# Sixteen feed-forward jobs of a mixture of experts: gates spread by DMA through HBM instead of by matmuls, silu and scan input in PSUM

## The chip, the cores and the metric

One NeuronCore of a Trainium2 chip runs the whole program. The time is device microseconds of one execution; lower is better. The kernel before took 817.22 us (median of 3 runs, 817.19 to 818.22). Engines are named as in the profile: PE is TensorE's matmul and PEld its weight load, DVE is VectorE, ACT is ScalarE, POOL is GpSimd, SP is SyncE, which here only issues DMAs.

## The reference

Input X is 8 x 512 x 128 (batch, token, feature), all in fp32. Four blocks follow each other, each as x = x + block(layernorm(x)):

```python
# 1 attention: rotary Q and K, softmax(Q K^T) * 0.9^|n-m|, times V (128 wide)
# 2 mixture of experts (ffn)
probs = softmax(xf @ router_w + router_b)              # 64 experts
tw, ti = top_k(probs, 8); tw = tw / sum(tw)            # the gates
routed = sum_e cw[:, e] * (silu(xf @ w1[e] + b1[e]) @ w2[e] + b2[e])   # hidden 32 each, cw = gate or 0
shared = sum_s silu(xf @ sw1[s] + sb1[s]) @ sw2[s] + sb2[s]            # 2 shared experts, hidden 256
# 3 scan over the 512 tokens, 32 states
state = tanh(state * exp(A) + (B_w x_t + B_b));  y = C_w state + C_b + D_w x + D_b
# 4 the same mixture of experts again, same weights
```

## The kernel before

**Stages.** Attention runs first, batch by batch. Then comes one long main stage. The tokens are cut in 8 chunks of 64 tokens of all 8 batches, which are 512 columns. A chunk goes through ffn (half 0), its part of the scan, and ffn again (half 1). The 16 ffn passes are 16 **jobs** in a fixed order (JOBS), with half 0 running 5 chunks ahead.

**Slots.** A job is 20 slots (NH): slots j = 0 to 3 are the shared experts' hidden units, 128 at a time, slots 4 to 19 are the 64 routed experts, 4 experts of 32 hidden units in each slot. The order of the work is written out by hand: `slots` walks over the slot numbers, and each engine issues, in its own queue, what is due in a slot. Nothing is reordered at run time; an instruction whose semaphore has not come holds up everything behind it on its engine.

**One slot.** PE makes the first product of slot n, three fp32r matmuls (L877 to L879) into one of two hidden banks; ACT applies silu from PSUM to SBUF, tile `hid` (L503). For a routed slot PE also makes a gate tile: a 0/1 matrix `sel` times `gateT` (experts x tokens) spreads each expert's gate over its 32 hidden partitions, one matmul of 512 columns into one of two gate banks (L887). It waits for `gated_ready`, DVE's multiplication two routed slots earlier. DVE multiplies the gate bank with `hid`, one slot behind (L651). Two slots behind, for 10 of 20 slots (SPLIT), ACT makes a high part `hid_hi` (L512), and three slots behind POOL (7 of 10, L435) or DVE (3 of 10, L658) makes the low part. Four slots behind PE adds the second product: three fp32r matmuls (L855, L856, L861), or one fp32 matmul that the trace shows as two records (L864). At the end of a job the biases b2, in two fp32r parts, are multiplied with `gateT` (L866, L867).

**Routing.** A job's gates are made by DVE between 9 and 3 slots before it begins (PREPARE): maxima, replace, below_max, reciprocal (after a tanh on ACT), choose, scale (L733), split (L737, L739: high and low part of the gates side by side, 128 columns). PE transposes them in slot +2 ("gateT") and ACT copies them out (L541).

**Scan.** Each of 512 steps is a DVE instruction `u` = st * aexp + bu (L667) and a tanh on ACT (L516), each waiting for the other; 9 steps are issued in 4 slots. `bu` is in SBUF and is written by DVE for a whole chunk (L753).

**SP** loads everything in front, and in the main stage only stores finished chunks (L374). PSUM has 8 banks: hidden 2, gate 2, second product 2, side work 2.

Of the kernel before, what the change touches and what calls it, by code (L numbers as in the profile page):

```python
# [25 lines left out]
NPB = 4  # L26

# [58 lines left out]
def scan_out_slot(c):  # L86
# [12 lines left out]
    "reciprocal": -6, "choose": -5, "scale": -4, "split": -3, "gateT": 2,  # L99
# [40 lines left out]
def program(nc, X, Wqk, Wv, ropes, Dtab, ident, W1, W2, B1, B2, SB2, RW, RB, Sel, Acol, BwT, Bb, Ck,  # L140
            CD, DwT, out):
    ctx = ExitStack()
    with ctx:
# [3 lines left out]
        def sem(name):  # L147
# [7 lines left out]
        hid_ps, gate_ps, y_ps, side = ps[0:2], ps[2:4], ps[4:6], ps[6:8]  # L155
# [9 lines left out]
        b2raw = sb("b2raw", [P, D])  # L165
        b2h = sb("b2h", [P, D], F32R)
        b2l = sb("b2l", [P, D], F32R)
# [4 lines left out]
        sel = sb("sel", [P, NR * P], F32R)  # L172
# [26 lines left out]
        bu = sb("bu", [P, NC, 2, TC])  # L199
# [19 lines left out]
        selraw = sb("selraw", [P, NR * P], within=attn)  # L219
# [5 lines left out]
        gateT = [sb(f"gateT{i}", [P, 512], F32R) for i in range(2)]  # L225
# [7 lines left out]
        gate2 = sb("gate2", [P, G, 2, NE])  # L233
# [14 lines left out]
        sel_ready = sem("sel_ready")  # L248
        split_b = sem("split_b")
# [31 lines left out]
        gateb_done = sem("gateb_done")  # L281
# [12 lines left out]
        ROUTE = 12  # L294

        ffn_loads = [(b1[:], B1), (b2raw[:], B2), (sb2[:], SB2), (rw[:], RW),
                     (rb[:], RB), (selraw[:], Sel), (acol[:], Acol), (bwT[:], BwT), (bb[:], Bb),
# [7 lines left out]
        def weight_group(g):  # L305
            return bass.ds(g * (NH * P // SPLITS), NH * P // SPLITS)

# [41 lines left out]
        def _(sp):  # L349
# [20 lines left out]
            for c in range(NC):  # L370
                sp.wait_ge(emptied[0], fills(0, "finish2", "transpose", c) + 1)
                for g in range(2):
                    dst = out_by_chunk[c:c + 1, g].rearrange("o t k d -> (o t) k d")
                    sp.dma_start(dst, res[g * TC:(g + 1) * TC, c]).then_inc(stored, 16)  # L374
            sp.wait_ge(stored, 32 * NC)

        @block.gpsimd
        def _(pool):
# [34 lines left out]
            pool.wait_ge(w_ffn, ALL_FFN)  # L413
            nc.gpsimd.tensor_scalar(b2h[:], b2raw[:], 1.0, 0.0, ALU.mult, ALU.add).then_inc(split_b, 1)
            nc.gpsimd.tensor_scalar(sel[:], selraw[:], 1.0, 0.0, ALU.mult, ALU.add).then_inc(sel_ready, 1)
# [25 lines left out]
        def _(act):  # L441
# [76 lines left out]
            def stages(s):  # L518
# [19 lines left out]
                for i, task in enumerate(("prepare1", "prepare2")):  # L538
                    for c in due(s, task, "gateT"):
                        act.wait_ge(filled[0], fills(0, task, "gateT", c) + 1)  # L540
                        nc.scalar.copy(gateT[job(i, c) % 2][:], side[0][:]).then_inc(emptied[0], 1)  # L541
# [7 lines left out]
        def _(dve):  # L549
# [90 lines left out]
            dve.wait_ge(split_b, 1)  # L640
            nc.vector.tensor_tensor(b2l[:], b2raw[:], b2h[:].bitcast(F32), ALU.subtract)
# [3 lines left out]
            def main(s):  # L645
                for q, j in behind(s, GATE_LAG):
                    if j >= NS:
                        n = q * NH + j
                        dve.wait_ge(silu_ready, n + 1)
                        dve.wait_ge(gateb_done, q * NR + j - NS + 1)  # L650
                        nc.vector.tensor_tensor(hid[:, n % NSB], gate_ps[j % 2][:], hid[:, n % NSB], ALU.mult).then_inc(gated_ready, 1)  # L651
# [9 lines left out]
            def step(c, t):  # L661
# [5 lines left out]
                nc.vector.scalar_tensor_tensor(u[:], before, aexp[:], bu[:, c, :, t], ALU.mult, ALU.add).then_inc(u_ready, 1)  # L667

            def spread(cols, n):
                return cols.broadcast_to([P, G, n])  # L670

            def stages(s):
# [8 lines left out]
                for i, task in enumerate(("prepare1", "prepare2")):  # L681
# [30 lines left out]
                    for c in due(s, task, "below_max"):  # L712
                        dve.wait_ge(route_step, job(i, c) * ROUTE + 2)
                        nc.vector.tensor_tensor(lg[:, 0], lg[:, 0], spread(top[:, :, 0:1], NE), ALU.subtract).then_inc(route_step, 1)
# [301 lines left out]
```

## Time and profile before

| | us |
|---|---|
| median of 3 runs | 817.22 |
| the profiled execution | 820.04 |
| its span, first to last instruction | 818.0 |
| PE busy in the span | 758.8 (93%) |
| DVE / ACT / POOL busy | 617.6 / 463.7 / 223.6 |
| first matmul of the main stage starts at | 158.6 |

The profile is one execution. Busy time counts an engine's instructions; for PE the ends are modelled and overlap, so a matmul's row duration (414 ns for L887, say) is longer than the time until the next one may start. "Idle before, releaser" is time in which an engine waited, and for what.

### The profile page before, as it was taken

The page shows a single profiled execution, that of the slowest core. Times are in us where ns is not written, and L with a number is a line of the kernel's source. Part 1 is how long each engine was busy: PE and PEld are TensorE (multiplying, and loading weights), DVE is VectorE, ACT ScalarE, POOL GpSimd, SP SyncE. Part 2 cuts the span into 40 slices and gives each one's busy share as a digit, 9 for nine tenths or more (in the row PEclk, how much of TensorE's full clock was granted, in tenths as well). Part 3 has the DMA queues.
Part 4 walks back from the last instruction along what each step waited for, and adds up shares of the span by engine and source line. Part 5 has one row for each costly group of instructions (what it writes and reads, how often), then busy time and mean ns, then how long its engine had stood idle before and what let it go on. Part 6 is the DMA issues. An engine that isn't in the chain of part 4 may idle for free.

```text
span 818.0 us, 10738 instructions
## 1 busy us (share of the span) xinstructions
PE 758.8 (93%) x3104; PEld 510.6 (62%) x3104; DVE 617.6 (76%) x1794; ACT 463.7 (57%) x1205; POOL 223.6 (27%) x195
## 2 busy tenths in 40 slices
PE   2899998599999999989999999999999999999997
PEld 1444544377766676757576767666766676677774
DVE  1577875576869797887979897889788978894642
ACT  0355464366555565746565756665666566756463
POOL 1134342032323131322222232222222322232221
PEclk9899999699999999999999999999999999999999
DMA  6700000000000000000000000000000000000000
GB/s 241 196 26 14 13 13 0 0 1 1 1 1 1 1 0 1 1 0 1 1 13 1 1 1 1 14 0 1 0 14 1 1 0 14 0 15 14 1 13 14
DMA packets 15577, 12.98 MB, mean 16 GB/s; under 512 B 1826, under 2 KB 14628, under 8 KB 15012
## 3 DMA queue, kind: packets, MB, share of 16 engines
q1 hardware_dynamic: 15236, 10.85, 4.8%
q10 hardware_dynamic: 288, 1.51, 0.5%
q8 instruction: 23, 0.38, 0.2%
q14 instruction: 30, 0.25, 0.1%
HBM read 10.25 MB, written 2.10 MB: 15 GB/s over the span
## 4 chain that ended last, share of the span: by engine, by line
PE 56%; DVE 23%; issue 10%; ACT 6%; POOL 3%; DMA 1%; POOLq 0%; DVEq 0%
PE bank L864 9%; DVE u L667 7%; PE bank L877 6%; DVE hid L651 6%; PE bank L879 5%; PE bank L878 5%; PE bank L887 5%; PE bank L797 3%; PE bank L765 3%; PE bank L780 3%; PE bank L861 3%; ACT hid L503 3%; PE bank L855 3%; PE bank L856 3%; ACT st L516 2%
## 5 line engine op out<-in xcount | busy, mean ns | idle before, releaser
L503 ACT ACTIVATE hid<-bank,b 128x512 f32<-128x512 f32 x320 | 217.3, 679 | 91.4 <-PE bank L879 90.2
L435 POOL TENSOR_TENSOR hid_lo<-hid,hid_hi 128x512 fp32r<-128x512 f32 x112 | 145.9, 1302 | 418.2 <-ACT hid_hi L512 418.2
L667 DVE SCALAR_TENSOR_TENSOR u<-st,aexp,bu 128x2 f32<-128x2 f32 x512 | 158.7, 310 | 63.9 <-ACT st L516 63.9
L651 DVE TENSOR_TENSOR hid<-bank,hid 128x512 f32<-128x512 f32 x256 | 174.6, 682 | 36.6 <-ACT hid L503 36.0
L516 ACT ACTIVATE st<-u 128x2 f32<-128x2 f32 x512 | 104.8, 205 | 156.3 <-DVE u L667 155.3
L877 PE MATMUL bank<-xh,w1l 128*128 128x512 f32 x320 | 163.5, 511 | 0.2 <-ACT hid L503 0.2
L864 PE MATMUL bank<-hid,w 128*128 128x512 f32 x320 | 163.2, 592 | 0.0
L879 PE MATMUL bank<-xh,w1h 128*128 128x512 f32 x320 | 127.1, 397 | 0.0
L878 PE MATMUL bank<-xl,w1h 128*128 128x512 f32 x320 | 126.9, 397 | 0.0
L887 PE MATMUL bank<-gateT,sel 128*128 128x512 f32 x256 | 106.0, 414 | 18.1 <-DVE hid L651 17.4
L512 ACT CAST hid_hi<-hid 128x512 fp32r<-128x512 f32 x160 | 97.4, 608 | 0.0
L887 PEld LDWEIGHTS bank<-gateT,sel 128*128 128x128 f32 x256 | 48.2, 188 | 47.0 <-DVE hid L651 37.4
L877 PEld LDWEIGHTS bank<-xh,w1l 128*128 128x128 f32 x320 | 61.1, 191 | 26.3 <-issue 17.4
L878 PEld LDWEIGHTS bank<-xl,w1h 128*128 128x128 f32 x320 | 61.4, 192 | 22.8 <-issue 16.0
L879 PEld LDWEIGHTS bank<-xh,w1h 128*128 128x128 f32 x320 | 60.7, 190 | 14.4
L864 PEld LDWEIGHTS bank<-hid,w 128*128 128x128 f32 x320 | 60.3, 189 | 13.4 <-issue 0.5
L861 PE MATMUL bank<-hid_lo,w2h 128*128 128x512 f32 x160 | 64.0, 400 | 0.9 <-POOL hid_lo L435 0.8
L855 PE MATMUL bank<-hid_hi,w2l 128*128 128x512 f32 x160 | 63.9, 399 | 0.0
L385 POOL TENSOR_TENSOR rstd<-veps,mhalf 128x4 f32<-128x4 f32 x32 | 32.8, 1024 | 112.4 <-DVE veps L561 111.8
L856 PE MATMUL bank<-hid_hi,w2h 128*128 128x512 f32 x160 | 63.2, 395 | 0.0
L658 DVE TENSOR_TENSOR hid_lo<-hid,hid_hi 128x512 fp32r<-128x512 f32 x48 | 32.8, 683 | 10.3 <-ACT hid_hi L512 10.3
L797 PE MATMUL bank<-kT,qT 128*128 128x512 f32 x64 | 33.5, 630 | 5.0 <-POOL kT L392 4.3
(100 smaller groups left out, 944.1 us busy)
## 6 DMA issues: line engine op xcount, KB each, us to landing
w<-W SPq DMA_DIRECT2D x2, 1280.0 KB, 7.9
xin<-X SPq DMA_DIRECT2D x8, 256.0 KB, 2.9
res<-X SPq DMA_DIRECT2D x16, 128.0 KB, 4.2
out<-res SPq DMA_DIRECT2D x16, 128.0 KB, 2.5
rope<-ropes ACTq DMA_DIRECT2D x1, 1024.0 KB, 5.7
selraw<-Sel SPq DMA_DIRECT2D x1, 1024.0 KB
dtab<-Dtab ACTq DMA_DIRECT2D x1, 448.0 KB, 6.8
wqk<-Wqk SPq DMA_DIRECT2D x1, 256.0 KB, 6.7
```

The costliest lines, as they stand in the source:

```text
L435: nc.gpsimd.tensor_tensor(hid_lo[:, n % NPB], hid[:, n % NSB], hid_hi[:, n % NPB].bitcast(F32), ALU.subtract).then_inc(lo_pool, 1)
L503: nc.scalar.activation(hid[:, n % NSB], hid_ps[n % 2][:], ACT.Silu, bias=b1[:, j:j + 1]).then_inc(silu_ready, 1)
L512: nc.scalar.copy(hid_hi[:, n % NPB], hid[:, n % NSB]).then_inc(hi_ready, 1)
L516: nc.scalar.activation(st[:, c, :, t], u[:], ACT.Tanh).then_inc(st_ready, 1)
L651: nc.vector.tensor_tensor(hid[:, n % NSB], gate_ps[j % 2][:], hid[:, n % NSB], ALU.mult).then_inc(gated_ready, 1)
L667: nc.vector.scalar_tensor_tensor(u[:], before, aexp[:], bu[:, c, :, t], ALU.mult, ALU.add).then_inc(u_ready, 1)
L861: nc.tensor.matmul(y[:], w2h[:, cols], low, start=False, stop=False).then_inc(used, 1)
L864: nc.tensor.matmul(y[:], w2[:, cols], hid[:, n % NSB], start=False, stop=False).then_inc(used, 1)
L877: nc.tensor.matmul(hid_ps[n % 2][:], w1l[:, cols], xh[q % 2][:], start=True, stop=False)
L878: nc.tensor.matmul(hid_ps[n % 2][:], w1h[:, cols], xl[q % 2][:], start=False, stop=False)
L879: nc.tensor.matmul(hid_ps[n % 2][:], w1h[:, cols], xh[q % 2][:], start=False, stop=True).then_inc(hid_done, 1)
L887: nc.tensor.matmul(gate_ps[j % 2][:], sel[:, g * P:(g + 1) * P], gateT[q % 2][:], start=True, stop=True).then_inc(gateb_done, 1)
```

## The change

- The matmuls that spread the gates (L887), `sel` and the gates' split in two parts are gone. `gateT` is 64 experts x 512 in plain fp32, and is transposed in slot -3 instead of +2.
- SP writes `gateT` to a DRAM tensor (128 KB), waits until it has landed, and reads it back with each expert's row repeated over 32 partitions: 16 DMAs of 256 KB per job, into 6 buffers of 4 slots each. Each DMA reaches 32 partitions.
- silu of the routed slots stays in PSUM; DVE multiplies PSUM by the spread gates in SBUF and writes `hid`.
- Three hidden banks instead of two. A first product now waits until DVE has multiplied (shared slots: ACT has read) the one three slots earlier.
- `bu` lies in the eighth PSUM bank. b2 is one fp32 matmul instead of two fp32r ones.

```diff
-    "reciprocal": -6, "choose": -5, "scale": -4, "split": -3, "gateT": 2,
+    "reciprocal": -6, "choose": -5, "scale": -4, "gateT": -3,
...
-        hid_ps, gate_ps, y_ps, side = ps[0:2], ps[2:4], ps[4:6], ps[6:8]
+        hid_ps, y_ps, side, bu = ps[0:3], ps[3:5], ps[5:7], ps[7]
...
-        gateT = [sb(f"gateT{i}", [P, 512], F32R) for i in range(2)]
+        gateT = [sb(f"gateT{i}", [NE, 512]) for i in range(2)]
+        spread = sb("spread", [P, NGB, GC, 512])          # NGB = 6, GC = 4
...
+            def spread_gates(q):                          # on SP
+                half, c = JOBS[q]
+                sp.wait_ge(emptied[0], fills(0, f"prepare{half + 1}", "gateT", c) + 1)
+                sp.dma_start(gates[q % 2], gateT[q % 2][:]).then_inc(gates_out[q % 2], 16)
+                sp.wait_ge(gates_out[q % 2], 16 * (q // 2 + 1))
+                by_group = gates[q % 2].rearrange("(h j i) t -> h i j t", j=GC, i=P // HE)
+                for h in range(NR // GC):
+                    n = q * (NR // GC) + h
+                    if n >= NGB:
+                        sp.wait_ge(gated_ready, (n - NGB + 1) * GC)
+                    for i in range(P // HE):
+                        src = by_group[h, i:i + 1].broadcast_to([HE, GC, 512])
+                        sp.dma_start(spread[i * HE:(i + 1) * HE, n % NGB], src).then_inc(spread_in[n % NGB], 16)
...
+            for s in range(FIRST_SLOT, LAST_SLOT):
+                for task in ("prepare1", "prepare2"):
+                    for c in due(s, task, "gateT"):
+                        spread_gates(job(int(task[-1]) - 1, c))
+                for c in due(s, "finish2", "add"):
+                    store(c)
...
-                    if n >= NSB:
-                        act.wait_ge(used, n - NSB + 1)
-                    nc.scalar.activation(hid[:, n % NSB], hid_ps[n % 2][:], ACT.Silu, bias=b1[:, j:j + 1]).then_inc(silu_ready, 1)
+                    act_out = hid_ps[n % NHP][:]
+                    if j < NS:
+                        act_out = hid[:, n % NSB]
+                        if n >= NSB:
+                            act.wait_ge(used, n - NSB + 1)
+                    nc.scalar.activation(act_out, hid_ps[n % NHP][:], ACT.Silu, bias=b1[:, j:j + 1]).then_inc(silu_ready, 1)
...
+                        dve.wait_ge(spread_in[r // GC % NGB], 16 * (P // HE) * (r // GC // NGB + 1))
+                        if n >= NSB:
+                            dve.wait_ge(used, n - NSB + 1)
                         dve.wait_ge(silu_ready, n + 1)
-                        dve.wait_ge(gateb_done, q * NR + j - NS + 1)
-                        nc.vector.tensor_tensor(hid[:, n % NSB], gate_ps[j % 2][:], hid[:, n % NSB], ALU.mult).then_inc(gated_ready, 1)
+                        nc.vector.tensor_tensor(hid[:, n % NSB], hid_ps[n % NHP][:], spread[:, r // GC % NGB, r % GC],
+                                                ALU.mult).then_inc(gated_ready, 1)
...
-                nc.vector.scalar_tensor_tensor(u[:], before, aexp[:], bu[:, c, :, t], ALU.mult, ALU.add).then_inc(u_ready, 1)
+                drive = bu_of(c).rearrange("p (g t) -> p g t", g=2)[:, :, t]      # bank 7
+                nc.vector.scalar_tensor_tensor(u[:], before, aexp[:], drive, ALU.mult, ALU.add).then_inc(u_ready, 1)
...
-                    nc.tensor.matmul(y[:], b2l[:], gateT[q % 2][:], start=False, stop=False)
-                    nc.tensor.matmul(y[:], b2h[:], gateT[q % 2][:], start=False, stop=True).then_inc(y_done, 1)
+                    nc.tensor.matmul(y[:], b2[:], gateT[q % 2][:], start=False, stop=True).then_inc(y_done, 1)
...
-                if n >= 2:
-                    pe.wait_ge(silu_ready, n - 1)
+                if n >= NHP:                              # NHP = 3
+                    wait_hidden(pe, (n - NHP) // NH, (n - NHP) % NH)
...
-                if j >= NS:
-                    if j == NS:
-                        half, c = JOBS[q]
-                        pe.wait_ge(emptied[0], fills(0, f"prepare{half + 1}", "gateT", c) + 1)
-                    if r >= 2:
-                        pe.wait_ge(gated_ready, r - 1)
-                    g = j - NS
-                    nc.tensor.matmul(gate_ps[j % 2][:], sel[:, g * P:(g + 1) * P], gateT[q % 2][:],
-                                     start=True, stop=True).then_inc(gateb_done, 1)
```

## Rows read from the trace of the kernel before

**Rows 1.** Page: busy us and share of the span of each engine.
```profile
PE 758.8 (93%) x3104; PEld 510.6 (62%) x3104; DVE 617.6 (76%) x1794; ACT 463.7 (57%) x1205; POOL 223.6 (27%) x195
```
**Rows 2.** Busy PE, PEld, DVE, ACT, POOL in stretches; then clock, DMA share, GB/s.
```profile
245.00:640.00 395.00, 376.90 (x1614) 263.66 (x1613) 336.31 (x1042) 244.78 (x735) 106.11 (x91) 1.00 0.01 3
...
640.00:812.00 172.00, 168.37 (x691) 119.11 (x689) 120.32 (x322) 102.43 (x239) 47.18 (x39) 1.00 0.03 7
...
400.00:600.00 200.00, 191.54 (x823) 134.39 (x822) 170.16 (x516) 126.69 (x381) 53.47 (x46) 1.00 0.02 5
```
**Rows 3.** PE in order of time (start us, us, line), within one slot.
```profile
404.85 0.39 PE L879 MATMUL bank<-xh,w1h 128*128 128x512 f32 x1
...
405.08 0.39 PE L887 MATMUL bank<-gateT,sel 128*128 128x512 f32 x1
...
405.31 1.02 PE L864 MATMUL bank<-hid,w 128*128 128x512 f32 x2
```
**Rows 4.** Waits of the whole span: engine line, releaser, us, times, longest.
```profile
PEld bank L887 <- DVE hid L651: 37.4, 55, 2.0
...
PE bank L887 <- DVE hid L651: 17.4, 22, 1.6
```
**Rows 5.** Groups by line, whole span: count, busy us, mean ns, idle before.
```profile
L887 PE MATMUL bank<-gateT,sel 128*128 128x512 f32 x256 | 106.0, 414 | 18.1 <-DVE hid L651 17.4
...
L866 PE MATMUL bank<-gateT,b2l 128*128 128x512 f32 x16 | 12.7, 797 | 0.0
...
L739 DVE TENSOR_TENSOR gate<-gate 128x256 fp32r<-128x256 f32 x16 | 11.3, 705 | 0.6
```
**Rows 6.** The same for DVE alone, from 400 to 600 us.
```profile
L667 DVE SCALAR_TENSOR_TENSOR u<-st,aexp,bu 128x2 f32<-128x2 f32 x213 | 67.1, 315 | 26.1 <-ACT st L516 26.1
L651 DVE TENSOR_TENSOR hid<-bank,hid 128x512 f32<-128x512 f32 x77 | 52.5, 682 | 0.2 <-ACT hid L503 0.2
```
**Rows 7.** Single lines: ns minimum/median/maximum, first and last start.
```profile
L667 DVE SCALAR_TENSOR_TENSOR u<-st,aexp,bu x512: 121/215/1269, 232.7 to 721.4; 128x2 f32<-128x2 f32 x171
...
L753 DVE TENSOR_SCALAR bu<-bank,bb x8: 339/344/350, 227.0 to 655.8; 128x128 f32<-128x128 f32 x8
...
L651 DVE TENSOR_TENSOR hid<-bank,hid x256: 627/682/693, 167.2 to 807.7; 128x512 f32<-128x512 f32 x128
```
**Rows 8.** POOL and DVE in order of time, around one low part.
```profile
405.40 1.46 POOL L435 TENSOR_TENSOR hid_lo<-hid,hid_hi 128x512 fp32r<-128x512 f32 x1 [5.09 <-ACT hid_hi L512]
...
405.91 0.97 DVE L667 SCALAR_TENSOR_TENSOR u<-st,aexp,bu 128x2 f32<-128x2 f32 x1
```
**Rows 9.** The start of the main stage, in order of time.
```profile
154.40 0.42 DVE L700 TENSOR_TENSOR lg<-bank,rb 128x256 f32<-128x256 f32 x1 [0.63 <-PE bank L921]
...
158.61 0.78 PE L877 MATMUL bank<-xh,w1l 128*128 128x512 f32 x1
...
161.01 0.42 DVE L733 TENSOR_TENSOR gate<-gate,ginv 128x256 f32<-128x256 f32 x1
...
162.76 0.66 PE L765 MATMUL bank<-idn,gate 128*128 128x128 f32 x4
```
**Rows 10.** Job 6's last routing step, and PE beginning slot begin - 2.
```profile
403.29 0.42 DVE L733 TENSOR_TENSOR gate<-gate,ginv 128x256 f32<-128x256 f32 x1
...
404.28 0.50 PE L877 MATMUL bank<-xh,w1l 128*128 128x512 f32 x1
```
**Rows 11.** DMA issues by line: queue, count, KB each, median us to landing.
```profile
xin<-X SPq DMA_DIRECT2D x8, 256.0 KB, 2.9
...
out<-res SPq DMA_DIRECT2D x16, 128.0 KB, 2.5
```
**Rows 12.** Two stretches while loads are in flight; last columns DMA share, GB/s.
```profile
15.00:20.00 5.00, 3.54 (x5) 1.18 (x4) 1.29 (x2) 0.00 (x0) 0.71 (x1) 1.00 1.00 410
30.00:35.00 5.00, 5.00 (x9) 2.03 (x9) 2.25 (x6) 2.44 (x6) 0.00 (x0) 0.71 0.99 236
```
**Rows 13.** SP's queue: the issue of one load (start us, us).
```profile
13.06 0.43 SPq L360 DMA_DIRECT2D w<-W  x1
```

More of the change, by code:

```diff
@@ L26 @@
 NPB = 4
+NHP = 3
+GC = 4
+NGB = 6
 SPLIT = (0, 1, 2, 3, 5, 7, 10, 12, 15, 17)
@@ L137, in nth, with program @@
     return q * len(chunks) + chunks.index(j) + 1
-def program(nc, X, Wqk, Wv, ropes, Dtab, ident, W1, W2, B1, B2, SB2, RW, RB, Sel, Acol, BwT, Bb, Ck,
-            CD, DwT, out):
+def program(nc, X, Wqk, Wv, ropes, Dtab, ident, W1, W2, B1, B2, SB2, RW, RB, Acol, BwT, Bb, Ck, CD, DwT,
+            gates, out):
     ctx = ExitStack()
@@ L293, in program @@
         stored = sem("stored")
-        ROUTE = 12
-        ffn_loads = [(b1[:], B1), (b2raw[:], B2), (sb2[:], SB2), (rw[:], RW),
-                     (rb[:], RB), (selraw[:], Sel), (acol[:], Acol), (bwT[:], BwT), (bb[:], Bb),
+        gates_out = [sem("gates_out0"), sem("gates_out1")]
+        spread_in = [sem(f"spread_in{i}") for i in range(NGB)]
+        ROUTE = 10
+        ffn_loads = [(b1[:], B1), (b2[:], B2), (sb2[:], SB2), (rw[:], RW),
+                     (rb[:], RB), (acol[:], Acol), (bwT[:], BwT), (bb[:], Bb),
                      (ck[:], Ck), (cd[:], CD), (dwT[:], DwT)]
@@ L369, in _, with store @@
                 load_x(b)
-            for c in range(NC):
+            def spread_gates(q):
[11 more added lines that the diff above has]
+                        sp.dma_start(spread[i * HE:(i + 1) * HE, n % NGB], src).then_inc(spread_in[n % NGB], 16)
+            def store(c):
                 sp.wait_ge(emptied[0], fills(0, "finish2", "transpose", c) + 1)
@@ L540, in stages @@
                         act.wait_ge(filled[0], fills(0, task, "gateT", c) + 1)
-                        nc.scalar.copy(gateT[job(i, c) % 2][:], side[0][:]).then_inc(emptied[0], 1)
+                        nc.scalar.copy(gateT[job(i, c) % 2][:], side[0][0:NE]).then_inc(emptied[0], 1)
                 for c in due(s, "scan_in", "transpose"):
@@ L732, in stages @@
                         dve.wait_ge(route_step, r + 9)
-                        nc.vector.tensor_tensor(gate[:], gate[:], spread(ginv[:].rearrange("p (k o) -> p k o", o=1), NE), ALU.mult).then_inc(route_step, 1)
-                    for c in due(s, task, "split"):
-                        r = job(i, c) * ROUTE
-                        dve.wait_ge(route_step, r + 10)
-                        nc.vector.tensor_copy(gate2[:, :, 0].bitcast(F32R), gate[:]).then_inc(route_step, 1)
-                        dve.wait_ge(route_step, r + 11)
-                        nc.vector.tensor_tensor(gate2[:, :, 1].bitcast(F32R), gate[:], gate2[:, :, 0], ALU.subtract).then_inc(route_step, 1)
+                        nc.vector.tensor_tensor(gate[:], gate[:], per_token(ginv[:].rearrange("p (k o) -> p k o", o=1), NE), ALU.mult).then_inc(route_step, 1)
                 for c in due(s, "scan_out", "add"):
@@ L974, in tables @@
     decay = (GAMMA ** np.abs(i - 3 * P - np.arange(P)[:, None])).astype(f)
-    sel = np.zeros((P, NR, P), f)
-    for j in range(NR):
-        for m in range(P):
-            e = j * (P // HE) + m // HE
-            sel[e, j, m] = sel[NE + e, j, m] = 1.0
-    return ropes, decay, np.eye(P, dtype=f), sel.reshape(P, NR * P)
+    return ropes, decay, np.eye(P, dtype=f)
 def kernel(**inputs):
@@ L1010 @@
     aps = [nc.dram_tensor(k, x.shape, F32, kind="ExternalInput").ap() for k, x in arrays.items()]
+    gates = nc.dram_tensor("gates", (2, NE, 512), F32).ap()
     out = nc.dram_tensor("out", (NB, L, D), F32, kind="ExternalOutput").ap()
-    program(nc, *aps, out)
+    program(nc, *aps, gates, out)
     r = run_bass_kernel_spmd(nc, [arrays], core_ids=[0])
```

44 lines of the change are left out of this document (16 added, 28 removed).

## The prediction

> **What bounds the kernel now.** I read the busy shares first [rows 1]: PE 93%, DVE 76%. Stage by stage [rows 2] PE stays above 95% in the main stage, and in the scan's stretch (245 to 640 us) DVE is at 85%. A PE row's duration overstates what a matmul costs: L887's rows last 0.39 us, but the next matmul starts 0.23 us after it (405.08 to 405.31 [rows 3]), so 0.23 us is its place in the queue. The waits [rows 4] name the one thing PE waits for in quantity: L887 waits for DVE's multiplication L651. DVE's own groups [rows 6] show why it is late. From 400 to 600 us DVE is busy 170.2 us and waits another 26.1 us for the scan's tanh, together 196 of 200. So in the scan's stretch PE and DVE bound it together, PE by its work and DVE by work plus the scan's round trips; outside it PE alone does.
>
> The stretch 400 to 600 holds 77 of L651, 16 to a job, so 96 slots: 2.08 us each. The main stage, 158.6 to about 813.5 us, is 16 jobs of 40.9 us. The sum below is made against the profiled execution, 820.0 us; the median of the runs is 2.8 us lower, and I take 2.8 off at the end.
>
> **The change part by part.**
>
> *The gate matmuls go.* 256 [rows 5] times 0.23 us [rows 3] = 58.9 us of PE's queue. Not the 106 us of the group's busy time, which counts overlaps twice.
>
> *Their wait goes.* The weight loader waited 37.4 us in 55 cases, PE itself 17.4 us [rows 4]. In each of the 55 cases the loader would in any case have been one matmul ahead, 0.23 us: 37.4 - 55 x 0.23 = 24.8 us. I take 24.8; the ends are 17.4 and 37.4.
>
> *b2.* Two fp32r matmuls (L866 at 0.80 us [rows 5], starts taken, 0.87 us for both) become one fp32 matmul of two records, which like L864 [rows 3] takes about 1.06 us until a next first product: +0.2 x 16 = +3 us, ends 0 and +6.
>
> *The start.* PE's queue now has the transposition of job 0's gates before its first product. The gates are ready at 161.43 (L733 [rows 9]); with four transposes the first product starts near 162.3 instead of 158.61: +3.7 us. The spread gates must then be there for slot 4. After the transposes: ACT's copy and hand-over 0.9, issue 0.43 [rows 13], the write 2.5 (128 KB as in L374's stores [rows 11]), four issues 1.7, landing 2.9 (256 KB [rows 11]): 8.4 us, at 170.7. PE has three banks, so it goes on until slot 7, which it reaches at about 171. So +3.7, ends +3 and +8.
>
> *DVE.* Per job it loses the split, L739 (0.7 us on average [rows 5]) and a copy of 0.28. The larger part is the scan's `u`. Its median is 215 ns but its maximum 1269 [rows 7], and the long ones lie beside a POOL low part: POOL starts at 405.40 for 1.46 us, a `u` at 405.91 takes 0.97 and ends with it [rows 8]. From 400 to 600 the mean is 315 [rows 6]: 213 x 0.10 = 21.3 us in 96 slots. `u` has two tensor inputs in SBUF. L651 and L753 have one in PSUM and are never above 693 and 350 ns [rows 7], though 6 of 8 L753 ran beside POOL. With `bu` in PSUM I expect `u` at 0.215 always. DVE's demand in the stretch: 170.2 - 21.3 - 5.8 (split, five times) = 143.1, plus the scan's waits of 26.1 = 169.2 us. PE's: 200 - 11 (its waits there) - 77 x 0.23 = 171.3. So PE keeps the lead by very little. For the multiplication I assume 682 ns as now: one input from PSUM, one from SBUF, as before. ACT, at 127 of 200 us [rows 2], has room either way.
>
> *New waits of PE.* A first product now needs DVE's multiplication three slots back, and the gate transposes come one slot after L733 instead of six. DVE's routing work is a lump of 7.0 us (154.40 to 161.43 [rows 9]) in six slots, 1.17 a slot. Beside it a scan slot costs DVE 0.68 + 2.25 steps x 0.215 + 0.1 (low parts) + 0.27 (26.1 / 96) = 1.53. Together 2.70 against a PE slot of (200 - 11) / 96 - 0.18 = 1.79: DVE falls back by 5.5 us. Three banks allow 3 x 1.79 less the 2.4 us that product, silu and multiplication need: 3.0. So 2.5 us of waiting per scan job. The same sum for the kernel before gives 3.4 us a job, 34 us for ten, where the loader's wait was 24.8 in all: the sum overstates by a third, so 1.8 us x 10 = 18. In the other jobs there is no such lag, but the transposes at slot -3 are tight: L733 ended at 403.71 and PE began the next slot at 404.28 [rows 10], and in the 15 jobs this margin lies between -0.3 and 2.3 us. That costs 0 to 1 us a job. Against both stand small waits of PE for high and low parts (13 us in the starts), part of which goes. I take +15; the ends are 0 (with those 13 gone as well) and +38.
>
> *The DMAs.* SP had nothing to do in the main stage; its new work per job is 17 issues, 17 x 0.43 = 7.3 us, in order with the stores, which wait for later events than the gates do. The data is 16 x 256 KB = 4.2 MB a job: 10 us at 410 GB/s, 18 us at 236 GB/s [rows 12], against a job of some 37 us. Latency: 8.4 us as above, against 7 slots x 1.79 + 2.4 = 14.9 us between the transposes and the first multiplication. The six buffers never hold it up, since group n waits for group n - 6, one and a half jobs back. So 0, with 6 us of slack on the latency; each microsecond beyond costs 16.
>
> Each of these DMAs reaches 32 partitions, and no row of this trace shows such a one at that size. The Trainium skill (SBUF — State Buffer, Door 1: The DMA port swizzle) says that DMA bandwidth depends on how many of the 16 SBUF ports the partitions reach, and by its table 32 partitions in a row reach 8: half the rate. By that rule a job's data takes an estimated 20 us and its first four DMAs some 2 us more, which the slack still covers; it raises the chance of the second rival, not the sum.
>
> **Sum.** -58.9 - 24.8 + 3 + 3.7 + 15 = -62.0; 820.0 - 62.0 = 758.0; less 2.8 = **755 us**, 7.6% faster.
>
> **The rivals.**
>
> *DVE stays the bound in the scan's stretch.* `u` is still blocked by POOL (its other input st and its scalar aexp remain in SBUF). Then DVE's demand is 169.2 + 21.3 = 190.5 of 200 us: the 395 us stretch loses 19 us, the rest of the main stage its 106 matmuls (24) and some 3 us of waits, and with b2 and the start 820.0 - 46 + 6.7 - 2.8 = 778 us. For it: `u` takes 1.27 us at worst [rows 7]. Against it: the PSUM readers are never slow. 12%.
>
> *The gates come late in each job.* The chain has six hand-overs and two trips to HBM, and a repeated row is read by all DMA engines at once. Three microseconds over the slack cost 16 x 3 = 48 us: 803 us. For it: no transfer of this form is in the trace. Against it: slack of 6 us. 7%.
>
> *The DMAs don't overlap: slower than before.* At the 2.9 us that one of 256 KB takes to land [rows 11], 16 in turn take 46.4 us and with the write 49 us a job. 16 x 49 = 784 instead of 655: 946 us. It decides from 2.5 us per DMA on (105 GB/s), where 16 of them fill the present job of 40.9. Against it: 236 and 410 GB/s with many in flight [rows 12]. 5%.
>
> *The removed wait comes back in full* (DVE's lag moves to the banks and to slot -3, +38 and more): 780 us. This and its neighbourhood is inside the forecast's upper end.
>
> **How the numbers follow.** Forecast 76%, rivals 12, 7 and 5. The forecast's own ends: all waits gone, 820.0 - 58.9 - 24.8 - 13 + 6.7 - 2.8 = 727; waits at +38: 778. The range 727 to 787 takes in the first rival and leaves out about 15%. Within 0.2% counts as no change. Faster: all but the last rival and a sliver of late gates, 0.93; same 0.02; slower 0.05.
>
> **What would show it.** Right: the second product starts 0.23 us after the last matmul of the first product; the scan's `u` has mean and median near 215 ns; PE's waits for DVE lie at the first matmul of a slot, 1 to 2 us a job, mostly in the last third of a job; the first product starts near 162.3 us; the DMA share in the main stage is near 0.3 and DVE never waits for the spread gates after job 0; a job takes about 37 us. Wrong: `u` with a mean of 0.3 (first rival); DVE idle before its multiplication, released by a DMA (second); a DMA share near 1 with jobs above 41 us (third); silu or the multiplication longer than 0.68 by more than 0.1 us, which I have not priced since both have room.

## The result, and the profile after

The changed kernel takes 789.2 us (median of 4 runs, 788.0 to 794.3) against 817.7 for the one before: ratio 0.965, 95% interval 0.963 to 0.968, so 28 us faster. The forecast was 755 us, range 727 to 787: the direction was right, the size was missed by more than half, and the time lies outside the range. The profiled execution after took 788.0 us, span 786.2, to be set beside a span of 818.0.

The page of the kernel after (busy us by engine; granted clock in 40 slices; the costliest groups; DMA issues with KB and us to landing):

```profile
PE 715.5 (91%) x2848; PEld 462.7 (59%) x2848; DVE 560.5 (71%) x1761; ACT 461.6 (59%) x1205; POOL 220.4 (28%) x193
...
PEclk9999999789999999999999999999999999999999
...
L528 ACT ACTIVATE bank<-bank,b 128x512 f32<-128x512 f32 x256 | 167.2, 653 | 99.3 <-PE bank L899 98.3
L678 DVE TENSOR_TENSOR hid<-bank,spread 128x512 f32<-128x512 f32 x256 | 174.7, 683 | 37.2 <-ACT bank L528 26.5
...
L696 DVE SCALAR_TENSOR_TENSOR u<-st,aexp,bank 128x2 f32<-128x2 f32 x512 | 106.6, 208 | 82.0 <-ACT st L541 80.6
...
L528 ACT ACTIVATE hid<-bank,b 128x512 f32<-128x512 f32 x64 | 43.6, 681 | 13.9 <-PE bank L899 13.1
...
spread<-gates SPq DMA_DIRECT2D x256, 256.0 KB, 9.6
...
gates<-gateT SPq DMA_DIRECT2D x16, 128.0 KB, 2.2
```

The busy shares of PE and of DVE have both fallen. `u` has come down to a mean of 208 ns, but its waits for the tanh have grown from 64 to 81 us. The waits of the kernel after (engine line, releaser, us, times, longest) show where PE stands now, in place of [rows 4]:

```profile
PEld bank L787 <- DVE gate L762: 27.2, 16, 2.9
...
PEld bank L897 <- DVE hid L678: 16.7, 40, 1.3
PE bank L787 <- DVE gate L762: 15.4, 13, 2.5
PEld bank L882 <- POOL hid_lo L457: 15.0, 23, 1.3
...
PEld bank L882 <- DVE hid_lo L686: 8.6, 15, 3.3
...
DVE hid L678 <- DMA spread<-gates: 6.1, 2, 4.4
```

The same places in the kernel before: `u`'s waits, then the low part, the first product and the gate transposes.

```profile
DVE u L667 <- ACT st L516: 63.9, 155, 3.3
...
PEld bank L861 <- POOL hid_lo L435: 2.5, 4, 0.8
PEld bank L861 <- DVE hid_lo L658: 2.1, 11, 0.2
...
PEld bank L877 <- ACT hid L503: 1.4, 4, 0.6
...
PEld bank L765 <- DVE gate L739: 0.7, 1, 0.7
```

In the kernel after, L787 are the gate transposes, L897 is the first matmul of a first product, L882 the matmul of a low part. Each is a place where PE did not wait, or hardly, before. I added up, over the main stage, the time from each matmul's start to the next one's start, by line; this includes every wait and every stretch at a lower clock:

| start to next start, summed over the main stage, us | before | after | difference |
|---|---|---|---|
| gate matmuls (L887 of before) | 64.3 | 0 | -64.3 |
| third matmul of a first product (before: waits for L887 behind it) | 98.9 | 75.7 | -23.2 |
| fp32 second products and gate transposes behind them | 112.4 | 133.1 | +20.7 |
| second and third matmul of a split product (wait for the low part) | 76.9 | 99.8 | +22.9 |
| first matmul of a first product | 111.6 | 117.5 | +5.9 |
| b2 | 14.9 | 17.7 | +2.8 |
| all other | 175.8 | 178.2 | +2.4 |
| main stage | 654.8 | 622.0 | -32.8 |

The first product starts at 159.62 us instead of 158.61, +1.0; with -32.8 that is the span's -31.8.

### The profile page after: what moved, and what is told of

Read it like the earlier page. It is cut to its first block, busy times and chain, and to the rows that moved or that the text cites. A ratio compares the mean times of both kernels' runs of the same rounds, so it can differ in the third digit from the quotient of the medians.

```text
span 786.2 us, 10206 instructions
## 1 busy us (share of the span) xinstructions
PE 715.5 (91%) x2848; PEld 462.7 (59%) x2848; DVE 560.5 (71%) x1761; ACT 461.6 (59%) x1205; POOL 220.4 (28%) x193
## 3 DMA queue, kind: packets, MB, share of 16 engines
q10 hardware_dynamic: 288, 1.51, 0.5%
## 4 chain that ended last, share of the span: by engine, by line
PE 58%; DVE 20%; issue 10%; ACT 6%; POOL 4%; DMA 2%; POOLq 0%; SPq 0%; DVEq 0%
PE bank L885 11%; PE bank L897 7%; PE bank L899 6%; PE bank L898 6%; DVE hid L678 5%; PE bank L787 4%; PE bank L819 4%; PE bank L882 3%; DVE u L696 3%; PE bank L802 3%; PE bank L876 3%; PE bank L877 3%; ACT bank L528 2%; PE bank L887 2%; PE bank L963 2%
## 5 line engine op out<-in xcount | busy, mean ns | idle before, releaser
L528 ACT ACTIVATE bank<-bank,b 128x512 f32<-128x512 f32 x256 | 167.2, 653 | 99.3 <-PE bank L899 98.3
L678 DVE TENSOR_TENSOR hid<-bank,spread 128x512 f32<-128x512 f32 x256 | 174.7, 683 | 37.2 <-ACT bank L528 26.5
L897 PE MATMUL bank<-xh,w1l 128*128 128x512 f32 x320 | 169.5, 530 | 5.7 <-DVE hid L678 5.5
L696 DVE SCALAR_TENSOR_TENSOR u<-st,aexp,bank 128x2 f32<-128x2 f32 x512 | 106.6, 208 | 82.0 <-ACT st L541 80.6
L897 PEld LDWEIGHTS bank<-xh,w1l 128*128 128x128 f32 x320 | 61.3, 192 | 49.1 <-issue 23.2
L882 PE MATMUL bank<-hid_lo,w2h 128*128 128x512 f32 x160 | 67.0, 419 | 9.9 <-POOL hid_lo L457 5.9
L898 PEld LDWEIGHTS bank<-xl,w1h 128*128 128x128 f32 x320 | 61.7, 193 | 23.5 <-issue 17.7
L528 ACT ACTIVATE hid<-bank,b 128x512 f32<-128x512 f32 x64 | 43.6, 681 | 13.9 <-PE bank L899 13.1
L882 PEld LDWEIGHTS bank<-hid_lo,w2h 128*128 128x128 f32 x160 | 30.4, 190 | 29.3 <-POOL hid_lo L457 15.0
L686 DVE TENSOR_TENSOR hid_lo<-hid,hid_hi 128x512 fp32r<-128x512 f32 x48 | 32.8, 684 | 13.3 <-ACT hid_hi L537 13.3
L802 PE MATMUL bank<-xT,wqk 128*128 128x512 f32 x64 | 34.6, 666 | 2.2 <-DVE rot L601 1.5
```

The source lines that it names most:

```text
L528: nc.scalar.activation(act_out, hid_ps[n % NHP][:], ACT.Silu, bias=b1[:, j:j + 1]).then_inc(silu_ready, 1)
L678: nc.vector.tensor_tensor(hid[:, n % NSB], hid_ps[n % NHP][:], spread[:, r // GC % NGB, r % GC], ALU.mult).then_inc(gated_ready, 1)
L696: nc.vector.scalar_tensor_tensor(u[:], before, aexp[:], drive, ALU.mult, ALU.add).then_inc(u_ready, 1)
L882: nc.tensor.matmul(y[:], w2h[:, cols], low, start=False, stop=False).then_inc(used, 1)
L897: nc.tensor.matmul(first[:], w1l[:, cols], xh[q % 2][:], start=True, stop=False)
L898: nc.tensor.matmul(first[:], w1h[:, cols], xl[q % 2][:], start=False, stop=False)
```

## The experiments

Two theories at first. **A:** each new wait of PE costs by its own place and goes when its place is mended. **B:** DVE's in-order queue together with the scan's round trips through ACT sets the pace in the scan's stretch; PE's waits show only where that lag comes out. All medians below stand beside runs of the kernel before on the same chip (817.5 to 818.8 us). The changed kernel is at 789.2.

**Gate transposes two slots later.**

```diff
-    "reciprocal": -6, "choose": -5, "scale": -4, "gateT": -3,
+    "reciprocal": -6, "choose": -5, "scale": -4, "gateT": -1,
```

> The changed kernel with the gate transposes in slot -1 instead of -3. In its trace PE loses some 20 us at these transposes (starts around them, 15 jobs). Theory A (each new wait of PE costs by its own place): 15 to 20 us less, 770 to 774. Theory B (PE's waits only show that DVE's queue, with the scan's round trips, is late; a wait removed in one place comes back in another): 0 to 6 us less, 783 to 789, with more waiting at the low parts and at the first products. Theory C (the DMAs have no slack): slower, since the spread gates have two slots, 3.5 us, less to arrive, up to +40 us.

809.8 us (ratio 0.992, 0.989 to 0.995), 20 us more. Waits of this kernel:

```profile
DVE hid L678 <- DMA spread<-gates: 31.4, 15, 5.3
...
PEld bank L882 <- DVE hid_lo L686: 26.3, 28, 3.0
...
PEld bank L787 <- DVE gate L762: 2.9, 1, 2.9
```

The waits at the transposes are gone but for one, and the time is worse: DVE now waits for the spread gates 15 times, 2.1 us each. Measured against the job's first product, the gates left 2.5 to 3.0 us later in seven jobs and 6.1 to 8.0 us later in eight, where PE's block for the scan's direct term stands between slots -3 and -1. The slack of 6 us in the prediction was not there in every job: in the changed kernel the first group of spread gates landed 0.6 to 6.9 us before its silu was done, and in seven of the 15 jobs after the first it was 1.3 us or less.

**Second product one slot later.**

```diff
-GATE_LAG, HI_LAG, LO_LAG, LAG = 1, 2, 3, 4
+GATE_LAG, HI_LAG, LO_LAG, LAG = 1, 2, 3, 5
-NPB = 4
+NPB = 5
```

> The changed kernel with the second product five slots behind the first instead of four, and one more buffer of hidden, high and low parts. PE waits some 23 us before the matmul of the low part and with it. Theory A: 10 to 20 us less, 769 to 779. Theory B: 0 to 6 us less.

789.5 us (0.968, 0.963 to 0.972): no change. The waits of this kernel:

```profile
PEld bank L897 <- DVE hid L678: 36.1, 46, 3.6
...
PEld bank L787 <- DVE gate L762: 23.8, 15, 2.9
...
PEld bank L882 <- POOL hid_lo L457: 0.5, 2, 0.3
```

The low part's 24 us are gone, and L897's have risen from 17 to 36: a wait taken away in one place came back in another. This is against A.

**Both** of these edits together.

> Gate transposes in slot -1 and the second product five slots behind. Theory A: the two gains add, 25 to 40 us less, 750 to 765. Theory B: below 10 us less, 780 or more, and DVE's busy time plus its waits for the scan's tanh stays at 95% or more of the scan's stretch.

804.9 us (0.985, 0.983 to 0.987). The gates are late here too (DVE waits 42.6 us for them in 18 cases), so it tells A and B no further apart.

**An eighth of the scan.** A step takes the state of eight steps before, and the semaphore counts are changed to match; this kernel leaves out the other steps.

```diff
-            return [(c, t) for t in range(k * STEPS_IN // SLOTS_IN, min(TC, (k + 1) * STEPS_IN // SLOTS_IN))]
+            return [(c, t) for t in range(k * STEPS_IN // SLOTS_IN, min(TC, (k + 1) * STEPS_IN // SLOTS_IN)) if t % 8 == 0]
```

> The changed kernel with only every eighth step of the scan (64 of 512; the other steps are left out, so the states between are zero). It removes 450 times two short instructions and the round trips. Theory A: the gate transposes still wait one slot after L762 (the routing lump remains), so at most 10 to 15 us less. Theory B: PE's waits for DVE almost vanish, 40 to 55 us less, 735 to 750, PE-bound like the jobs without scan.

763.6 us (0.934, 0.932 to 0.936), 26 us less: between the theories. In time the scan is worth half of the 50 us that PE newly waits, not all. The transposes and the first products keep most of their waits (L787 still waits 17.3 us for L762, L897 15.2 for L678); those at the low parts fell from 24 to 6 us.

**No spread DMAs after the first six groups of slots** (job 0 and half of job 1), once with the transposes at -3 and once at -1. Afterwards DVE multiplies by what lies in the buffers, and its wait for a landing asks for the first one only:

```diff
+                if q >= 2:
+                    return
                 half, c = JOBS[q]
...
                     if n >= NGB:
-                        sp.wait_ge(gated_ready, (n - NGB + 1) * GC)
+                        break
```

> The changed kernel with the gates spread by DMA for the first six groups of slots only (jobs 0 and 1); afterwards DVE multiplies by what lies in the six buffers, and no DMA runs (the output is not the reference's). If the DMAs cost nothing beyond the waits that the trace names (6.1 us before L678, twice), 6 us less than the changed kernel: 783. If their traffic or their lateness costs more in ways that the waits don't name, 10 us less or more.

791.3 us (0.966, 0.962 to 0.970). The 58 MB of DMA left out of 64 beside the main stage cost nothing that can be measured.

> The same without DMAs after the first six groups, and with the gate transposes in slot -1 instead of -3. It repeats the two-slots-later experiment with the arrival of the gates taken out. If that one was slower only because the gates arrive late, and the transposes' place costs as much as PE waits there (some 18 us), 765 to 770. If PE's waits at the transposes only show DVE's lag and come back elsewhere, within 6 us of the run without DMAs and the transposes at -3.

797.3 us (0.974, 0.969 to 0.979), 6 us more. Later transposes are no gain even where the gates are not late after job 1. The waits of the weight loader do not account for it: those at the transposes fell from 27.2 to 2.9 us, and those at the first products and low parts rose by 10 in all. Of the 7.0 us between the two profiled spans, 3.4 lie ahead of the main stage, and the mean granted clocks of the runs are 0.961 to 0.971 against 0.973 to 0.978; so this part stays open. Against the 809.8 us above, 12 of the 20 us were the gates' lateness.

**Routing two slots earlier,** from the statistics to the scaling, with the transposes kept.

```diff
-    "stats": -19, "aggregate": -18, "apply0": -16, "apply2": -15, "transpose": -12, "high": -10,
+    "stats": -21, "aggregate": -20, "apply0": -18, "apply2": -17, "transpose": -14, "high": -12,
...
-    "reciprocal": -6, "choose": -5, "scale": -4, "gateT": -3,
+    "reciprocal": -8, "choose": -7, "scale": -6, "gateT": -3,
```

> The changed kernel with stats to scale of each job's preparation two slots earlier and the gate transposes still in slot -3, so that three slots lie between scale (L762) and the transposes, and the gates leave when they did before. Theory A (the place costs): 15 to 20 us less, 769 to 774. Theory B (DVE's lag shows elsewhere): 0 to 8 us less.

794.9 us (0.971, 0.969 to 0.974), 6 us more. Both theories forecast no loss. Its waits:

```profile
PEld bank L897 <- DVE hid L678: 34.3, 60, 1.6
...
PEld bank L882 <- POOL hid_lo L457: 22.6, 26, 1.1
...
PEld bank L787 <- DVE gate L762: 2.9, 1, 2.9
```

The waits at the transposes have gone and those at the first products and low parts have come in their place, with the gates as early as ever: A is out. Why it is slower than the changed kernel was not settled: the lump now meets other DVE work of the job before, but no run isolates that.

**bu in SBUF again.**

```diff
-        hid_ps, y_ps, side, bu = ps[0:3], ps[3:5], ps[5:7], ps[7]
+        hid_ps, y_ps, side = ps[0:3], ps[3:5], ps[5:7]
+        bu = sb("bu", [P, 512])
```

> The changed kernel with bu in SBUF again (one part undone). POOL's low parts block u again: its mean goes from 208 to some 300 ns, 45 us of DVE. If DVE and the scan's round trips set the pace in the scan's stretch, most of that is paid: 20 to 45 us more, 810 to 834. If PE sets it, below 8 us more.

810.1 us (0.990, 0.987 to 0.992), 21 us more. DVE's group of this kernel:

```profile
L697 DVE SCALAR_TENSOR_TENSOR u<-st,aexp,bu 128x2 f32<-128x2 f32 x512 | 158.8, 310 | 63.3 <-ACT st L542 62.4
```

The mean is 310 ns again, near the 315 of [rows 6]. 52 us more of DVE's time, of which the waits for the tanh gave back 19 (63.3 against 82.0), cost 21.

**The kernel before without its gate matmuls:**

```diff
                     if r >= 2:
-                        pe.wait_ge(gated_ready, r - 1)
+                        return
...
-                        dve.wait_ge(gateb_done, q * NR + j - NS + 1)
+                        dve.wait_ge(gateb_done, min(2, q * NR + j - NS + 1))
```

> The kernel BEFORE with only the first two gate matmuls of the run made (L887); afterwards DVE multiplies by what lies in the two gate banks, so the output is not the reference's. Everything else stays: two hidden banks, bu in SBUF, the split, transposes in slot +2. It removes the 59 us of PE's queue and the waits at L887 (24 us). If PE's queue is what costs, 65 to 80 us less than before: 737 to 752. Theory B (DVE with the scan's round trips sets the pace in the scan's stretch, and PE's freed time becomes waiting): about what the whole change gave plus nothing, 780 to 800, since here u is still blocked by POOL.

814.5 us (0.996, 0.993 to 0.998). This is the central result: the largest two terms of the forecast, -58.9 and -24.8, taken alone, give 4 us. The kernel leaves out all but the first two gate matmuls, and DVE multiplies by what lies in the gate banks. The page's engine row, the clock and a stretch of this kernel:

```profile
PE 729.5 (90%) x2850; PEld 472.4 (58%) x2850; DVE 619.3 (76%) x1794; ACT 463.2 (57%) x1205; POOL 223.6 (28%) x195
...
PEclk9899999699979899999999999999899999999999
...
400.00:600.00 200.00, 184.50 (x736) 121.63 (x735) 168.22 (x510) 124.75 (x376) 52.65 (x44) 0.97 0.02 4
```

Its waits:

```profile
PEld bank L877 <- ACT hid L503: 33.5, 46, 1.6
PEld bank L861 <- POOL hid_lo L435: 26.8, 31, 1.3
...
PEld bank L861 <- DVE hid_lo L658: 16.0, 25, 1.0
```

From 400 to 600 us DVE is as busy as before (168 and 170 us, [rows 2]) for about the same number of slots (74 multiplications, 77 before). PE has less to do and waits at the first product and at the low part instead. Counted from start to start as in the table above, the main stage is 3.9 us shorter: 63.8 us of gate matmuls and 21.2 behind the first products went, 50.1 came at the low parts and 23.1 at the fp32 second products. PE also runs slower: the mean granted clock is 0.961 instead of 0.985.

**Two hidden banks.**

```diff
-NHP = 3
+NHP = 2
```

> The changed kernel with two hidden banks instead of three (one part undone). A first product then needs DVE's multiplication only two slots back, and by the time of silu and multiplication (2.4 us of 3.9 for two slots) PE would wait in nearly every routing slot. If the third bank is what lets PE run ahead: 15 to 60 us more, 805 to 850. If the low part and the transposes hold PE just as tightly: below 8 us more.

803.4 us (0.980, 0.976 to 0.983), 14 us more: just under the lower end of the first case. The third bank is a part of the gain. Again the waits only changed place: those of L897 for DVE rose from 17 to 82 us, those at the transposes fell from 27 to 7 and those at the low parts from 24 to 2.

**The scan without round trips.** Each u has its own place and takes the state of the chunk before:

```diff
-                if c or t:
-                    dve.wait_ge(st_ready, c * TC + t)
-                before = st[:, c, :, t - 1] if t else st[:, (c - 1) % NC, :, TC - 1]
+                if c and t == 0:
+                    dve.wait_ge(st_ready, c * TC)
+                before = st[:, (c - 1) % NC, :, t]
```

> The changed kernel with all 512 u instructions and all 512 tanhs, but each u takes the state of the chunk before (same step) instead of the last step's, and writes a place of its own, so DVE never waits for a tanh inside a chunk (the states are not the reference's). DVE's busy time stays, its 80 us of waiting for the scan's tanh go. Theory B1 (the round trips through ACT's queue, where the tanh stands behind a silu that waits for PE, cost): 18 to 28 us less, 761 to 771, as with an eighth of the scan. Theory B2 (DVE's busy time costs): 0 to 8 us less.

774.6 us (0.948, 0.944 to 0.952), 15 us less, between the two. The waits of `u` fell from 82 us to 1, as this kernel's group shows. Its busy time fell by 14 us though the mean of one is the same, since consecutive ones now overlap:

```profile
L696 DVE SCALAR_TENSOR_TENSOR u<-st,aexp,bank 128x2 f32<-128x2 f32 x512 | 92.8, 206 | 1.0 <-ACT st L541 1.0
```

So of the scan's 26 us some 15 lie in the round trips. That the rest lies in the instructions is only the difference of two runs.

**Gate transposes one slot later.**

```diff
-    "reciprocal": -6, "choose": -5, "scale": -4, "gateT": -3,
+    "reciprocal": -6, "choose": -5, "scale": -4, "gateT": -2,
```

> The changed kernel with the gate transposes in slot -2, one slot later and still ahead of the block for the scan's direct term in that slot. From the run with slot -1 (DVE waited 2.1 us a job for gates that left 3.6 to 7.4 us later) the gates have about 3 us of slack, so they arrive in time. Theory A: 8 to 15 us less than 789. Theory B: within 4 us of 789.

791.2 us (0.964, 0.959 to 0.970): no change, as B said. But the expectation that the gates would arrive in time did not hold:

```profile
DVE hid L678 <- DMA spread<-gates: 19.2, 8, 4.1
```

The late gates may have hidden a gain, so this run decides nothing against A; the routing two slots earlier does.

**The same number of matmuls again.**

```diff
+                if j >= NS:
+                    nc.tensor.matmul(first[:], w1h[:, cols], xh[q % 2][:], start=True, stop=True)
                 nc.tensor.matmul(first[:], w1l[:, cols], xh[q % 2][:], start=True, stop=False)
```

> The changed kernel with one more fp32r matmul of 512 columns in every routed slot, ahead of the first product and overwritten by it: 256 matmuls, the 59 us of PE's queue that the change took away. If PE's queue bounds: 45 to 59 us more, 835 to 848. If DVE with the scan's round trips sets the pace and PE's 50 us of waits have room for it: 5 to 25 us more in the stretches where PE does bound (the last jobs, and the jobs with the scan's direct term), 794 to 814.

827.4 us (1.011, 1.009 to 1.012), 38 us more: two thirds of the 59 are paid. B in its pure form falls here: in the changed kernel PE's queue is a bound too.

**The layernorm's last step on POOL,** in the main stage: taken out of DVE's queue, and put on POOL behind the same semaphores.

```diff
+            def apply(n, x, y, blocks, i):
+                pool.wait_ge(rstd_ready[i], n + 1)
+                for k in blocks:
+                    last = nc.gpsimd.tensor_scalar(y[:, k], x[:, k], mv[i][:, k, 0:1], rstd[i][:, k:k + 1],
+                                                   ALU.subtract, ALU.mult)
+                if 3 in blocks:
+                    last.then_inc(ln_step[i], 1)
...
-                        for c in due(s, task, f"apply{k}"):
-                            ln_apply(NB + job(i, c), res[:, c], xn, (k, k + 1))
```

> The changed kernel with the layernorm's last step in the main stage (L591, 96 instructions of 128 x 128) on POOL, which is busy 28%, instead of DVE: some 40 us off DVE. By the slope of the run with bu in SBUF (21 us for 48 us of DVE time) 12 to 18 us less than 789: 771 to 777. If DVE's time is not what costs, or POOL's own port conflicts with DVE eat it: within 5 us of 789.

780.9 us (0.955, 0.951 to 0.959), 8 us less than the changed kernel: less than the 12 to 18 that the slope of bu's run said. Its engines, then POOL's group, then the scan's `u`:

```profile
PE 709.4 (91%) x2848; PEld 462.5 (60%) x2848; DVE 528.3 (68%) x1665; ACT 460.8 (59%) x1205; POOL 302.1 (39%) x289
```

```profile
L461 POOL TENSOR_SCALAR xn<-res,mv,rstd 128x128 f32<-128x128 f32 x64 | 55.4, 878 | 0.1
```

```profile
L710 DVE SCALAR_TENSOR_TENSOR u<-st,aexp,bank 128x2 f32<-128x2 f32 x512 | 106.8, 209 | 98.4 <-ACT st L555 96.8
```

DVE is 32 us less busy, but `u` waits 98 us for the tanh instead of 82: half of the relief came back as waiting. POOL takes 0.88 us for what DVE did in 0.34 in the median (0.45 on average, since single ones took up to 1.18); at 39% busy it had the time.

The same with the second product one slot later:

> The same with the second product five slots behind the first, with one more buffer. If DVE's total time sets the pace the extra slot changes nothing again: within 4 us of the run with the layernorm on POOL. If with DVE relieved the low part's deadline is what is left: 5 to 12 us less than that run.

779.7 us (0.952, 0.949 to 0.956): the same within the spread. These two beat both kernels, by 8 to 10 us against the changed one.

**The kernel before without gate matmuls, and with bu in PSUM.** One gate bank, the other holds `bu`; all gate matmuls but the first are left out.

```diff
-        hid_ps, gate_ps, y_ps, side = ps[0:2], ps[2:4], ps[4:6], ps[6:8]
+        hid_ps, gate_ps, bu, y_ps, side = ps[0:2], [ps[2], ps[2]], ps[3], ps[4:6], ps[6:8]
```

> The kernel before without its gate matmuls (all but the first left out, DVE reads one gate bank; the output is not the reference's) and with bu in the PSUM bank that this frees. The run without the gate matmuls alone stood at 814.5. If the unblocked u is a gain of DVE's pace it is worth the same 20 us here: 792 to 798. If it needs the third hidden bank or silu in PSUM as well: 805 or more.

787.0 us, 27 us less than without the gate matmuls alone, and as fast as the changed kernel, without its third bank, its DMAs and silu in PSUM. The unblocked `u` is worth that much once the gate matmuls are gone. Its four runs lie apart: 781.7 and 782.0 at a mean granted clock of 0.977, 791.9 at 0.964 and 794.1 at 0.960. The ratio of 0.959 (0.953 to 0.966) leaves out the slowest; by ratios the gain over the kernel without the gate matmuls is 30 us.

## Why the prediction was wrong

Six medians, by what they left of the two queues:

| us | u blocked by POOL (bu in SBUF) | u free (bu in PSUM) |
|---|---|---|
| PE's queue with 256 more matmuls | 817.7 (before) | 827.4 with the rest of the change |
| without them | 814.5; 810.1 with the rest of the change | 787.0; 789.2 with the rest of the change |

PE relieved alone: 4 us. Both: 28 to 31 us. DVE relieved alone is not measured: 827.4 holds the rest of the change too, its extra matmuls stand at another place, and no run frees `u` in the kernel before while the gate matmuls stay. In the changed kernel either one costs when it is put back: 38 us for PE's 59, 21 us for DVE's 52.

Two queues carried nearly the same load, and each held the other: DVE's `u` waits for a tanh that stands behind a silu on ACT, the silu waits for PE, and PE waits for DVE. The traces show the ring. Of `u`'s 81 us of waits in the kernel after, 70 have a tanh that starts right behind other work of ACT, and in 35 of them that work is a silu that had itself waited; in the kernel before it is 47 and 16 of 64 us. Removing work from PE alone turned most of it into waiting there; a lower clock took a part of the rest, as priced below.

Point by point:

- *Reading of the bound:* "PE and DVE bound it together" in the scan's stretch was right; "outside it PE alone does" cannot be read off either, since the kernel without gate matmuls gained 4 us in all. I then priced the change as if PE were the bound everywhere.
- *Gate matmuls and their wait,* -58.9 and -24.8: -64.3 and -23.2 in the starts. Right as terms, wrong as gains: alone they are worth 4 us.
- *b2,* +3: +2.8. *The start,* +3.7: +1.0. The gates were ready at 158.9, 2.5 us earlier than before, as the front of the kernel ran earlier (the granted clock in its first 30 us was 1.00 instead of 0.93; that this is the reason is not shown). The +1.0 owes that to luck.
- *DVE:* `u` at 209 ns median, 219 at most, and silu and multiplication within 0.03 us of what they were: right. The demand was taken as 143 busy and 26 waiting in 96 slots. In the kernel after, 400 to 600 us hold 82 of L678, 102 slots, with 155 busy and 36 waiting: 1.51 us of work a slot, where I had 1.49, but 0.35 of waiting where I had 0.27. The round trips' wait was carried over as a constant; it grew with the waits of the silus ahead of the tanhs.
- *New waits of PE,* +15: **this is the step that failed.** The table has +20.7 at second products and transposes, +22.9 at the low parts, +5.9 at the first products, 49.5 in all. I took the three banks as PE's whole allowance against DVE's lag. The low part was not in the sum as a deadline: the second product stands four slots behind the first, and behind the multiplication it also needs the high part (0.6 us) and the low part (0.7 us on DVE, 1.3 on POOL). And the transposes at slot -3 were put at 0 to 1 us a job where the trace has 27.2 us of weight-loader waits in 16. I also scaled the estimate of 25 down to 18 and then to 15 by what the old kernel had shown. The end of +38 was too low too. With 49.5 in place of 15 the sum for the profiled executions comes out at -27.5 us, against the -31.8 measured.
- *DMAs,* 0: right in the time (791.3 without them), for a wrong reason in part. Landing takes 9.6 us, not 2.9: 16 go out in 7.4 us, and at the rate below their data needs some 20. The DMA share in the main stage is 0.56, not 0.3. A 10 us stretch of the kernel after shows the rate:

```profile
283.00:293.00 10.00, 10.00 (x40) 6.65 (x39) 7.90 (x25) 7.79 (x25) 2.64 (x3) 1.00 1.07 212
```

  All 16 DMA engines are busy at 212 GB/s, where the first stretch of [rows 12] has 410 at the same share. These DMAs reach 32 partitions each, and half the rate is what the Trainium skill (SBUF — State Buffer, Door 1: The DMA port swizzle) gives for 8 of 16 ports. The trace agrees with that but does not single it out, for the size of the packets differs too. The packets of this stretch, and those of the two of [rows 12], 15 to 20 and 30 to 35 us:

```profile
DMA packets 1164, 2.12 MB, mean 212 GB/s; under 512 B 131, under 2 KB 131, under 8 KB 1164
```

```profile
DMA packets 216, 2.05 MB, mean 410 GB/s; under 512 B 16, under 2 KB 16, under 8 KB 16
...
DMA packets 2438, 1.18 MB, mean 236 GB/s; under 512 B 132, under 2 KB 2438, under 8 KB 2438
```

  With packets of some 0.5 KB all engines are busy at 236 GB/s as well. No run separates the two. The slack was 3.5 us on average and not 6, and about 1 in half of the jobs.
- *Rivals:* the first gave 778 by a blocked `u`. `u` was not blocked, yet the scan was worth half of the stage's new waits (26 us of 50): nearer in the number, wrong in its cause, so by luck. The DMA rivals did not happen at slot -3; the second did at slot -1 (20 us more, 12 of them by the gates' arrival). The last one, the removed wait coming back in full at 780 us, had the right mechanism, and the wait that came was 49.5 us.

The clock is a rival for a part of this. In the kernel without gate matmuls the mean granted clock of 0.961 against 0.985 is, over some 815 us, about 19 us of full-speed time. What such time costs can be read from runs of one and the same kernel. With the gate transposes one slot later the four runs took 786.5 and 787.1 us at 0.978 and 0.977, and 795.3 and 796.5 at 0.966 and 0.962: 9 us more for about 11 us of full-speed time. The last kernel above shows the same, 11 us for about 12. So an estimate from these runs is that some 15 to 18 of the 19 us were paid, out of the 80 that separate -58.9 and -24.8 from the 4 us gained. The rest, more than 60, is left to waiting. It is an estimate because no run held the clock: the waits and the lower clock may in part have one cause. For the changed kernel, at 0.981 in the profiled execution, the same estimate is 3 us.

In the changed kernel the clock fell to its lower level three times after the first product of the main stage, each time within 0.7 us of the end of the four pairs of small fp32 matmuls of the scan's direct term (each matmul shown as two records), in which PE had worked without a gap. In the kernel before it fell once, at the same place. Two stretches of the kernel after, in place of [rows 2], with the clock third from the end, and two matmuls in the first of them:

```profile
275.00:280.00 5.00, 5.00 (x14) 3.49 (x14) 1.88 (x6) 2.40 (x8) 1.28 (x1) 0.66 1.08 229
400.00:405.00 5.00, 5.00 (x19) 3.76 (x18) 1.25 (x5) 1.18 (x3) 0.00 (x0) 0.71 0.66 158
```

```profile
277.82 0.63 PE L898 MATMUL bank<-xl,w1h 128*128 128x512 f32 x1
278.25 0.63 PE L899 MATMUL bank<-xh,w1h 128*128 128x512 f32 x1
```

0.66 and 0.71 are means of 5 us at 2.4 and 1.2 GHz. In such a piece an fp32r matmul takes 0.43 us to the next instead of 0.23. PE at the lower clock is late for ACT, and so for DVE.

## What to carry to other kernels

When a second engine's busy time plus its waits for round trips fills the stretch (here 196 of 200 us), work removed from the busiest engine can become waiting. Leave it out alone first, then relieve the second engine alone, and add gains only for what moves together. List every deadline that a lagging engine feeds, not only the buffer that was enlarged; with in-order queues the tightest of them takes over, and mending it moves the wait to the next.

## What was not expected of the hardware

- A DVE instruction of two elements a partition took up to 1.27 us beside a POOL instruction, and 0.22 at most with its input moved to PSUM. The Trainium skill (SBUF — State Buffer, Who interferes with whom) has it that a DVE instruction with two SBUF inputs contends with POOL's reads; here that was worth 21 us of the whole in the changed kernel and 27 in the one before without its gate matmuls.
- silu of 128 x 512 takes 653 ns from PSUM to PSUM and 681 from PSUM to SBUF (groups of the kernel after). By the Trainium skill (ScalarE: Activation LUTs, Step-by-step: what each stage is for) PSUM is the faster destination; the difference is 28 ns.
- Taking work off PE lowered its mean granted clock: 0.985 before, 0.961 without the gate matmuls. Between runs of one kernel, too, the slower ones are those with the lower clock (796.5 us at 0.962, 786.5 at 0.978).
